# Row chunks of an adjacency matrix stored each as a compact block instead of as slices of longer rows, in a graph layer on 8 cores

**Profile.** The page is one execution under the profiler, slowest core; times in us unless marked ns, Lnnn a source line. Parts: engine busy times, 40 slices in busy tenths (PEclk is TensorE's granted clock), DMA queues, the critical chain, the costliest instruction groups (busy, mean ns, idle before and its releaser), DMA issues.

```text
span 824.8 us, 2994 instructions; the slowest of 8 cores (822.8 to 824.8 us)
## 1 busy us (share of the span) xinstructions
PE 353.9 (43%) x618; PEld 153.1 (19%) x618; DVE 338.0 (41%) x478; ACT 258.9 (31%) x300; POOL 320.4 (39%) x403
## 2 busy tenths in 40 slices
PE   0253253243323513315544253525344353888646
PEld 0121121111111101102211121212111111333435
DVE  2434334332442434335444444334533444545445
ACT  1323223322332322223333333323432333534432
POOL 5553653643624264666631443144224323220000
PEclk9966766756666758666567766676767577799988
DMA  9999999999999999999999999999999999999995
GB/s 271 341 345 338 340 346 334 345 343 342 342 344 346 341 339 346 342 344 344 348 344 341 343 342 344 343 340 347 339 345 345 344 342 346 346 344 347 341 344 188
DMA packets 23204, 278.33 MB, mean 337 GB/s; under 512 B 2577, under 2 KB 2962, under 8 KB 3730
## 3 DMA queue, kind: packets, MB, share of 16 engines
q1 hardware_dynamic: 23186, 278.15, 98.6%
HBM read 277.09 MB, written 1.05 MB: 337 GB/s over the span
## 4 chain that ended last, share of the span: by engine, by line
DMA 87%; DVE 9%; POOL 2%; issue 1%; SPq 0%; PE 0%; POOLq 0%; DVEq 0%
DMA chunk<-adj_rows 87%; DVE parts L420 8%; POOL lane_sums L320 1%; POOL lane_sums L319 1%; DVE x_own L473 0%; POOL h_own L304 0%; SPq L246 0%; DVE stats L408 0%; POOL root L344 0%; SPq L235 0%; POOL rstd L277 0%; PE banks L542 0%; POOLq L84 0%; DVE newton_row L427 0%; DVE meanvar L412 0%
## 5 line engine op out<-in xcount | busy, mean ns | idle before, releaser
L483 PE MATMUL banks<-t_tiles,dh 128*128 128x512 f32 x416 | 293.3, 871 | 439.4 <-ACT dh L387 439.4
L420 DVE TENSOR_REDUCE parts<-chunk 128x1 f32<-128x2048 f32 (+2 forms) x115 | 256.4, 2229 | 381.3 <-DMA chunk<-adj_rows 381.1
L355 ACT ACTIVATE chunk<-chunk 128x2048 f32<-128x2048 f32 (+2 forms) x115 | 214.3, 1864 | 395.5 <-DMA chunk<-adj_rows 395.2
L483 PEld LDWEIGHTS banks<-t_tiles,dh 128*128 128x128 f32 x416 | 114.2, 289 | 617.3 <-issue 617.3
L344 POOL TENSOR_TENSOR root<-total,minus_half 128x1 f32<-128x1 f32 x56 | 31.0, 554 | 265.9 <-DVE total L466 265.4
L299 POOL TENSOR_SCALAR var_eps<-meanvar 128x2 f32<-128x2 f32 x32 | 7.3, 228 | 197.0 <-DVE meanvar L412 196.8
L387 ACT ACTIVATE dh<-x_ring,scale 128x256 f32<-128x256 f32 x52 | 26.4, 508 | 150.4 <-DVE scale L442 150.4
L320 POOL TENSOR_TENSOR lane_sums<-lane_sums,t_tiles 128x1024 f32<-128x1024 f32 x28 | 65.5, 2341 | 2.2
L319 POOL TENSOR_TENSOR lane_sums<-lane_sums,t_tiles 128x1024 f32<-128x1024 f32 x28 | 65.6, 2343 | 1.0 <-DMA t_tiles<-adj_cols 0.2
L304 POOL TENSOR_SCALAR x_ring<-x_ring,meanvar 128x256 f32<-128x256 f32 x56 | 63.7, 1146 | 2.9
L427 DVE TENSOR_SCALAR newton_row<-root,total 128x1 f32<-128x1 f32 x56 | 15.3, 273 | 85.2 <-POOL root L344 85.2
(11 more groups left out here) (47 smaller groups left out, 109.1 us busy)
## 6 DMA issues: line engine op xcount, KB each, us to landing
chunk<-adj_rows SPq DMA_DIRECT2D x111, 2048.0 KB, 25.5
t_tiles<-adj_cols SPq DMA_DIRECT2D x28, 1024.0 KB, 31.0
x_ring<-x_rows SPq DMA_DIRECT2D x7, 1024.0 KB, 26.7
t_own<-adj_cols SPq DMA_DIRECT2D x4, 1024.0 KB, 33.2
x_own<-x_rows SPq DMA_DIRECT2D x1, 1024.0 KB, 34.0
chunk<-adj_rows SPq DMA_DIRECT2D x1, 1024.0 KB, 19.3
out_rows<-x_own SPq DMA_DIRECT2D x3, 256.0 KB, 2.6
chunk<-adj_rows SPq DMA_DIRECT2D x1, 512.0 KB, 20.1
```

The costliest lines, as they stand in the source:

```text
L355: nc.scalar.activation(rows, rows, ACT.Copy, accum_out=part_of(tile, 2 * i + 1)).then_inc(act_summed, 1)
L420: nc.vector.tensor_reduce(part_of(tile, 2 * i), chunk_of(n)[:, 0:half], AX, ALU.add).then_inc(dve_summed, 1)
L483: last = nc.tensor.matmul(m_ps[:, IH * f + k, :], features[:, P * f:P * f + P], t_of(tile)[:, BANK * k:BANK * k + BANK], start=start, stop ...
```

**Starting point.**

- time, median of 3: 827.61 us (827.49 to 827.66)
- span of the profiled execution, slowest core: 824.8 us (cores: 822.8 to 824.8)
- bytes moved by DMA, one core: 278.33 MB, mean 337 GB/s
- DMA packets, one core: 23,204
- TensorE / VectorE / ScalarE / GpSimd busy: 43% / 41% / 31% / 39%
- mean granted TensorE clock, of full speed: 0.72

**Reference program.**

```python
def reference(x, adj, W, b):            # x 8192x256, adj 8192x8192, W 256x256, float32
    h = jnp.maximum(_layernorm(x, axis=-1), 0.0)
    adj_hat = adj + jnp.eye(adj.shape[0], dtype=adj.dtype)
    d = 1.0 / jnp.sqrt(adj_hat.sum(axis=1))
    norm_adj = d[:, None] * adj_hat * d[None, :]
    return x + (norm_adj @ h) @ W.T + b
```

**Patch.** The host stores adj_rows as [tile, chunk, 128 rows, 4,096 + 64 elements] instead of [tile, 128 rows, 8,192 + 64 elements]. A chunk's 128 runs of 16 KB then lie 16,640 bytes apart in a block of 2,129,920 bytes of its own; before they lay 33,024 bytes apart, and the other chunk of the tile lay in the gaps. The load takes the chunk's block by index. The bytes loaded, the runs, their number and length, the order and the buffers stay as they are.

```diff
@@ the loads of the chunks, on the queue
-                sp.dma_start(chunk_of(n), adj_rows[tile, :, first:first + width]
+                sp.dma_start(chunk_of(n), adj_rows[tile, first // CHUNK, :, first % CHUNK:first % CHUNK + width]
                              ).then_inc(landed(n)[0], 16)
@@ the layout, on the host
         rows = adj[order[:FT * P]].reshape(FT, P, N)
         cols = adj[own].T[order].reshape(TILES // 2, 2, P, OWN).transpose(0, 2, 1, 3)
-        rows = np.pad(rows, ((0, 0), (0, 0), (0, PAD)))
+        rows = rows.reshape(FT, P, N // CHUNK, CHUNK).transpose(0, 2, 1, 3)
+        rows = np.pad(rows, ((0, 0), (0, 0), (0, 0), (0, PAD)))
```

**Estimate beforehand.** The prediction took the stream of DMA loads to bound the kernel: 278.33 MB at the rate, plus an untouched tail (803.5 to 824.8 us). With the rate nearly unchanged it forecast 827.3 us, range 820 to 834 us.

**Outcome.** Change in run time: +0.52%.

| | before | after |
|---|---|---|
| time, median of 4 | 827.63 us (827.49 to 827.97) | 832.01 us (831.42 to 833.57) |
| ratio, 95% interval | | 1.0052 (1.0039 to 1.0066) |
| span of the profiled execution, slowest core | 824.8 us | 829.3 us |
| spans of the cores | 822.8 to 824.8 us | 826.1 to 829.3 us |

A forecast was written before the change was run, and what follows sets the result against it.

The forecast's parts named there:

- What bounds the kernel: At the row-chunk loads: DMA engines busy 1.00 between 40 and 780 us at 342 to 345 GB/s; no engine becomes the limit.
- The new addresses are served at a rate with no clear sign against the old one: At the row-chunk loads: rate within some tenths of a per cent of the old; 0.42 chance of time within 0.2%.
- a hint: Loads at 660 to 780 us, row chunks only, 345 GB/s; at 40 to 240 us, with dense adj_cols loads, 342.
- odd multiples of 256 bytes: Distance between a chunk's runs in both layouts; lower address bits were to step from run to run as before.
- The size of the rate: Over the load stream: one tenth of a per cent of rate was held to be worth 0.8 us.
- The tail, of which the change touches nothing: After the last landing, 803.5 us to the end at 824.8 us: claimed to stay as before.
- The way to the other side: Steady stretch: lost interleaving lowers 344 to about 341 GB/s, 7 us more, 835 us; chance of slower 0.28.

**Why the prediction missed the direction.**

The main cause of the 0.52%: the 128 runs of one load now lie 16,640 bytes apart instead of 33,024. With the distance put back to 33,024 bytes, and successive loads left in different blocks as after the change, the kernel took 827.09 us beside 828.02 us of the one before, ratio 0.9987. In the trace the close runs show in the time of single packets: the slowest of the 16 KB packets get slower, and so do the 8 KB packets, all but 128 of whose 5,268 belong to arrays that weren't changed. All layouts whose loads have a source of two dimensions, by the distance of the runs of one load; the packets' times are means over the eight cores of one execution, the spread is the mean over all loads from the first to the last of a load's sixteen landings:

| distance, bytes | what else | ratio to before (95%) | 16 KB packet, 99th percentile, ns | 8 KB packet, mean, ns | spread, us |
|---|---|---|---|---|---|
| 16,384 | own block, no gap | 1.0084 (1.0066 to 1.0102) | 1,497 | 391.3 | 7.7 |
| 16,640 | own block: the change | 1.0052 (1.0039 to 1.0066) | 1,514 | 383.7 | 4.8 |
| 24,832 | own block, wide gap | 1.0048 (1.0036 to 1.0061) | 1,478 | 382.0 | 5.2 |
| 33,024 | the kernel before | 1 | 1,428 | 377.8 | 3.8 |
| 33,024 | chunk of a tile 28 later in the gap | 0.9987 (0.9976 to 0.9998) | 1,424 | 378.1 | 4.5 |
| 33,024 | as before, one unused row per tile | 1.0015 (1.0004 to 1.0026) | 1,422 | 378.9 | 4.1 |
| 37,120 | as before, longer rows | 1.0014 (1.0000 to 1.0027) | 1,443 | 379.3 | 4.5 |
| 65,792 | four chunks interleaved | 1.0002 (0.9991 to 1.0013) | 1,362 | 376.6 | 4.2 |

The three with less than 25,000 bytes cost 0.5 to 0.8%, the other variants between nothing and 0.15%. The two packet columns part these two groups without an overlap, though they come from different chips; the spread doesn't (4.5 us at 0.9987, 4.8 us at 1.0052). The change and the layout with a far tile's chunk in the gap are the nearest pair: both have successive loads in different blocks, and with the runs moved apart the whole cost was gone. Some of the 0.52% can be placement: the array of the change is larger by 32,768 bytes per tile, and one unused row of 33,024 bytes per tile alone cost 0.15%. Two things weren't separated. Where the runs of a load lie closer, the load as a whole also covers less memory (2.1 MB instead of 4.2 MB), and the next chunk starts at another distance. Why close runs are served worse isn't settled either, nor why 24,832 bytes cost as much as 16,640.

Point by point:

- **What bounds the kernel: right.** The prediction held that the stream of loads sets the time, and that no engine can become the limit where the chunks are loaded. After the change the DMA engines were still busy 1.00 of every steady stretch, and the two sums took 256.4 and 214.6 us as before. The Trainium skill, "HBM Reference", section "Specifications (TRN2)", gives about 358 GB/s as a core's share when both cores of a memory domain stream; the trace comes to within 5% of it, with 342 to 345 GB/s before and 341 to 344 after over the cores.
- **The new addresses are served at a rate with no clear sign against the old one: wrong, and this is the step that failed.** The rate was allowed some tenths of a per cent either way, with a forecast of 827.3 us, as before. It had a sign: the packets of all loads took 1.8 us more for each engine, the last load was complete 2.9 us later, and the time was 4.4 us longer. The step was argued from a hint: the stretch with loads of dense runs (8,448 bytes apart) moved 342 GB/s, the one with wide runs alone 345, and the prediction took this for noise on both sides, "no better rate" and "no penalty". The lower rate of the dense stretch had the sign of the outcome. It wasn't proof, as these loads also have shorter runs and another array; but as the only row that bore on the question it should have moved the chances to slower. The argument that both distances are odd multiples of 256 bytes doesn't tell the good from the bad: 24,832 and 37,120 are such multiples as well, and lie on different sides. The one distance that isn't, 16,384, was the slowest, so it may still count for something; its interval only touches that of the change.
- **The size of the rate: small, and found in an unexpected place.** The mean packet of the rows did not get slower (764.5 ns before, 763.7 after). Their times became more uneven: the median fell from 669 to 638 ns, the 99th percentile rose from 1,428 to 1,514. The landings of a load late in the run lie 6.8 us apart from the first to the last, against 5.4 us. The packets of 8 KB, which the change hardly touched, took 383.7 ns instead of 377.8. That is 5,268 x 5.9 ns / 16 = 1.9 us for each engine, and all packets together 1.8 us more. The mean of the last load's landings came 2.2 us later, its last share 2.9 us later.
- **The tail, of which the change touches nothing: wrong by 0.3 us, perhaps by 0.9 us.** From the last landing to the end it took 10.7 us instead of 9.7. The load that completes the last tile but one came 3.7 us later, the last load only 2.9 us; on four of the eight cores TensorE was still at work on two blocks of matmuls (6.53 and 3.45 us on the slowest core) when the last tile's scale was ready, and the final products waited for it, 0.8 us on the slowest core and 0.3 us more than before on the mean. The other 0.7 us are the time to the landing of the last store, 3.3 us instead of 2.6. That this came of the change isn't shown: over the layouts of the table it lay between 2.5 and 3.5 us and didn't go with the cost (3.1 us at 1.0002, 3.0 us at 1.0084). The sum of the mean span: 2.2 us by which the last load's landings came later on the mean, another 0.7 us for the last of them, and 0.9 us of tail, 3.8 us together; the slowest core lost 4.5 us and the time 4.4 us.
- **The way to the other side: the right direction, half of the reason wrong, and too large.** It blamed the lost interleaving of a tile's two chunks, by which simultaneous runs would fall on fewer parts of the memory, and put 7 us on it, where 4.4 us were measured. With the distance of before and a chunk of a far tile in the gaps, successive loads no longer share a stretch, and the time was 0.9987 of before: the interleaving isn't the reason. That runs read at the same time fall on fewer parts of the memory is neither shown nor ruled out. In the stretch of row chunks alone the rate fell from 345 to 343 GB/s on the slowest cores, and 803 us cost 2.2 us, 0.3%, not 0.9%.
- **A contiguous block is not by itself the good layout.** The Trainium skill, "DMA: Bandwidth & Descriptors", section "Latency and other measured facts", advises for row distances of large powers of two: "Pad the row pitch by a few KiB (+4 KiB restored full rate; +192 B did not), or lay tiles out contiguously". Here the contiguous block (distance 16,384) was the slowest layout of the table, at 0.84% over before, and rows 33,024 bytes apart, a mere 256 bytes over 32 KB, the best together with 65,792. The case of that page is one of far larger distances and losses; for this one the measurement decides.

How the later landings follow from the slower packets is an inference. In the last sixth of the run the spread was 11.5 us in the block without gaps (1.0084), but also 6.1 us with 37,120 bytes (1.0014) and 5.9 us with 65,792 (1.0002), against 6.8 us for the change, so the spread goes with the cost only roughly.

**What to carry to other kernels.**

In a kernel whose DMA engines are never idle, a layout in memory that changes neither bytes nor runs can still move the time by half a per cent, and denser is not better: test the distance between the runs of a load, and don't expect that putting a tile in one compact block helps. The mean rate and the mean packet of the changed loads show next to nothing of it. Look at the slowest packets and at the packets of the loads that weren't changed. The sixteen landings of each load say when its consumer can start, but a wider spread alone isn't a cost. Check also whether later loads shift work of another engine into the tail. When an experiment changes an address, keep the number of its dimensions, or run a control that changes the form alone.

**What the runs showed of the hardware beyond that.**

- A load of 128 runs of 16 KB, issued with a source of two dimensions (128 x 4,096), moved 336 GB/s for the core in the changed kernel; with a source of three dimensions (16 x 8 x 4,096) and the same 23,204 packets, at nearly the same addresses, 221 GB/s. The mean packet of 16 KB took 1,172 ns instead of 764, the time was 1.516 of before (1.509 to 1.524), and cores differed widely (1,163 to 1,257 us). The Trainium skill, "DMA: Bandwidth & Descriptors", section "The descriptor swizzle", says that a transfer to 128 partitions is dealt out so that each engine writes one port of the SBUF. No run here shows how the form with three dimensions was dealt out, so that this order was lost is only a possible reason.
- The shortest quarter of the 16 KB packets took about 611 ns in every layout of the table; the mean of 764 ns (762 to 769 over the layouts) is 1.25 times that.
- One unused row of 33,024 bytes behind every tile, with nothing else changed, gave 1.0015 (1.0004 to 1.0026): differences of a tenth of a per cent between layouts can come from placement alone.
